# A graph block on one core: the first pass shared out anew among the engines, the node pass written out, and the keys' total summed on VectorE

**Profiler page.** The page is one execution under the profiler, slowest core; times in us unless marked ns, Lnnn a source line. Parts: engine busy times, 40 slices in busy tenths (PEclk is TensorE's granted clock), DMA queues, the critical chain, the costliest instruction groups (busy, mean ns, idle before and its releaser), DMA issues.

```text
span 669.0 us, 15657 instructions
## 1 busy us (share of the span) xinstructions
PE 544.6 (81%) x4555; PEld 465.0 (70%) x4556; DVE 486.7 (73%) x1875; ACT 253.4 (38%) x685; POOL 412.7 (62%) x441
## 2 busy tenths in 40 slices
PE   0008999989999589998989898989898989899820
PEld 0004767758989478887878787878787878788710
DVE  4984667656574487787878787877777787888766
ACT  3494333326767143333333333333333333333302
POOL 7266565646777477776767676767676767670005
PEclk9999999997999899999999999999999999999955
DMA  9256567663555444443444443444344444441006
GB/s 239 79 143 176 157 177 227 188 219 96 165 155 154 116 130 130 128 134 117 127 118 124 120 122 118 125 118 128 118 124 114 126 119 119 118 121 31 1 0 191
DMA packets 58762, 87.18 MB, mean 130 GB/s; under 512 B 13310, under 2 KB 45581, under 8 KB 58702
## 3 DMA queue, kind: packets, MB, share of 16 engines
q0 software_dynamic: 18816, 51.41, 27.4%
q1 hardware_dynamic: 38864, 33.38, 16.7%
q10 hardware_dynamic: 1022, 1.59, 0.8%
HBM read 70.33 MB, written 16.00 MB: 129 GB/s over the span
## 4 chain that ended last, share of the span: by engine, by line
PE 55%; DVE 25%; issue 8%; DVEq 5%; ACT 4%; ACTq 1%; DMA 0%; SPq 0%
PE bank L1428 8%; PE bank L1440 8%; PE bank L1242 8%; PE bank L1409 7%; PE bank L1281 7%; PE bank L1362 3%; DVE work L1025 3%; PE bank L1352 3%; DVE cnt L847 3%; PE bank L1289 2%; DVEq L837 2%; PE bank L1399 2%; PE bank L1246 2%; DVE onehot L832 2%; DVE node_w L1207 1%
## 5 line engine op out<-in xcount | busy, mean ns | idle before, releaser
L498 POOL DMA_INDIRECT rows<-table,src_t x392 | 376.0, 959 | 180.8 <-PE bank L1246 87.1
L1242 PEld LDWEIGHTS bank<-onehot,rows 128*128 128x128 f16 x1568 | 85.1, 99 | 67.4 <-issue 61.2
L1242 PE MATMUL bank<-onehot,rows 128*128 128x96 f16 x1568 | 99.5, 207 | 35.5 <-DVE cnt L847 25.7
L832 DVE TENSOR_SCALAR onehot<-keyrow,key_t 128x96 f16<-128x96 f16 x392 | 89.3, 269 | 52.2 <-issue 19.3
L1409 PE MATMUL bank<-node_w,acc 128*125 128x256 f32 x400 | 97.5, 388 | 0.0
L1428 PE MATMUL bank<-work,node_w 128*128 128x125 f32 x800 | 95.4, 277 | 1.0 <-ACT work L674 1.0
L1428 PEld LDWEIGHTS bank<-work,node_w 128*128 128x128 f32 x800 | 91.4, 192 | 1.6 <-ACT work L674 1.6
L1440 PE MATMUL bank<-node_w,work 128*125 128x256 f32 x400 | 90.6, 379 | 0.8 <-ACT work L689 0.8
L845 DVE TENSOR_TENSOR acc<-bank,acc 128x192 f32 x196 | 69.9, 357 | 20.2 <-PE bank L1246 16.5
L1409 PEld LDWEIGHTS bank<-node_w,acc 128*125 128x125 f32 x400 | 74.3, 191 | 10.5
L1440 PEld LDWEIGHTS bank<-node_w,work 128*125 128x125 f32 x400 | 73.1, 188 | 11.0 <-ACT work L689 1.0
(11 more groups left out here) (226 smaller groups left out, 808.0 us busy)
## 6 DMA issues: line engine op xcount, KB each, us to landing
rows<-table,src_t POOLq DMA_INDIRECT x392
xt_d<-acc SPq DMA_DIRECT2D x25, 125.0 KB
work<-xt_d SPq DMA_DIRECT2D x25, 125.0 KB, 2.9
work<-xn_d SPq DMA_DIRECT2D x24, 128.0 KB
work<-base_d SPq DMA_DIRECT2D x24, 128.0 KB
xn_d<-acc SPq DMA_DIRECT2D x25, 112.0 KB
base_d<-work SPq DMA_DIRECT2D x25, 112.0 KB
out<-node_w SPq DMA_DIRECT2D x5, 560.0 KB
```

Of the source, the lines that this page charges most:

```text
L498: return pool.indirect_dma_start(into, None, table, bass.IndirectOffsetOnAxis(ap=idx, axis=0))
L832: dve.tensor_scalar(onehot[:, span(slots[k], 1), :].rearrange("p o n -> p (o n)"), keyrow[:, :], key_t[:, k, span(g, 1)], None, ALU.is_equ ...
L1242: pe.matmul(bank[b][:, h * WIN:(h + 1) * WIN], rows_k[k][:, part * C + h * P:part * C + (h + 1) * P], hot_k[k], start=k == 0 and part == 0 ...
```

**Timings so far.**

- time, median of 3 runs: 669.95 us (669.37 to 670.07)
- profiled execution: 670.7 us, span 669.0 us
- busy: TensorE, VectorE, ScalarE, GpSimd: 544.6, 486.7, 253.4, 412.7 us
- first pass, 0 to 53 us: the same four: 4.35, 37.52, 33.41, 28.14 us
- keys and values, 53 to 147 us: 91.38, 60.24, 30.61, 56.80 us
- mixing pass, 147 to 217 us: 67.84, 41.55, 46.29, 48.25 us
- node pass, 217 to 632 us: 375.91, 323.45, 138.60, 270.84 us
- selection and output, 632 to 669 us: 5.17, 23.96, 4.50, 8.69 us
- ScalarE's idle time before the second chunk's deviation, at 22.69 us: 10.80 us, ended by VectorE
- ScalarE's last clear of the first pass, at 48.32 us: 4.14 us
- TensorE's idle time before the node pass's first own-part product, at 222.11 us: 2.25 us, ended by the load of its rows

**Reference program.**

```python
def _rgcn(node_features, edge_index, edge_type, rel_weight, root_weight, rgcn_bias):
    src, dst = edge_index[0], edge_index[1]
    out = node_features @ root_weight + rgcn_bias
    for r in range(4):
        trans = node_features @ rel_weight[r]
        mask = edge_type == r
        ssum = segment_sum(where(mask[:, None], trans[src], 0.0), dst)
        cnt = segment_sum(mask, dst)
        out = out + ssum / maximum(cnt, 1.0)[:, None]
    return out

def gnn(x):
    u0 = _rgcn(x, ...)
    a = sigmoid(concatenate([u0, x], axis=1) @ att_weight.T + att_bias)
    return tanh(u0) * a + x * (1.0 - a)

def mix(x):                                  # 8 heads of 32
    q, k, v = split(x @ w_qkv + b_qkv)       # per head
    k, v = ln(k, kln_g, kln_b), ln(v, vln_g, vln_b)
    ret = q @ (k.T @ v / HW) + x             # per head
    return gelu(ret @ w1 + b1) @ w2 + b2 + x

def ffn(x):
    weights = x @ wr + br
    sel = the 1561 nodes of largest weight   # top_k(1562) without the last
    y = gelu(x[sel] @ w1 + b1) @ w2 + b2
    return x.at[sel].add(y * weights[sel])

xn = layernorm(x)
x = x + gnn(xn) + mix(xn)
return x + ffn(layernorm(x))
```

**Change tried.** Four things change. In the first pass the key and value weights are centred by TensorE (turned, multiplied by a centring matrix, with ScalarE copying the results), the bias of keys and values likewise; the accumulator's clearing is shared between ScalarE, one plane after each of five chunks, and VectorE at the start, and other clears move into the second pass. The keys' total is added up tile by tile by VectorE in SBUF, with two one-column products after the last tile, where each tile had two. The first node tile's rows are loaded four stores before the end of the mixing pass. VectorE's node pass is written out, and the six columns of a step are loaded one by one, each between an instruction and the wait for it in the step before, where one instruction loaded six at the head of a step.

```diff
-    def __call__(self, ins):
+    def __call__(self, ins, beside=None):
         self.n += 1
         ins.then_inc(self.sem, 1)
+        if beside is not None:
+            beside()
         self.eng.wait_ge(self.sem, self.start + self.n)
...
+        wqkvT = acc[:, last_plane:last_plane + 1536].rearrange("p (k n) -> p k n", k=6)
+        centering = acc[:, rest_at + 1032:rest_at + 1160]
+        bias_rows = acc[:, rest_at + 1160:rest_at + 1550].rearrange("p (k n) -> p k n", k=6)
...
+        k_total = work[:, 3300:3300 + C]
...
             for i in range(TILES):
                 sp.wait_ge(mixed, i + 1)
                 store_rows(base_d, i, m_out[i % 4], base_stored[i % 4])
-
-            def load_turned(t):
-                sp.dma_start(n_xt.rearrange("p h n -> p (h n)"), tile_of(t, xt_d)).then_inc(n_xt_in, 16)
-
-            load_turned(Tile(None, 0))
-            load_rows(n_xn, Tile(None, 0), xn_d)
+                if i == TILES - 4:
+                    load_turned(Tile(None, 0))
+                    load_rows(n_xn, Tile(None, 0), xn_d)
+
             for k in range(4):
                 sp.wait_ge(base_stored[k], 32 * len(range(k, TILES, 4)))
             load_rows(n_base, Tile(None, 0), base_d)
...
-            pool.memset(cnt[:, :].bitcast(i32), 0).then_inc(cnt_cleared, 1)
+            pool.memset(count_words[:, :, 0:LOW // 2].bitcast(i32), 0).then_inc(cnt_cleared, 1)
...
-            clear(planes[:, 0:RELS, 0:LOW])
+
+            act.activation(small[:, 43:44], eps_col, ACT.Sqrt)
...
-                if c == 3:
+                if c == 0:
+                    act.wait_ge(wkv_turned, 1)
+                    for k in range(3):
+                        last = act.activation(wqkvT[:, 2 * k:2 * k + 2, :].rearrange("p k n -> p (k n)"), bank[1 + k][:, :],
+                                              ACT.Copy)
+                    last.then_inc(wkvt_ready, 1)
+                if c == 1:
+                    act.wait_ge(wkv_centered, 1)
+                    for a in range(2):
+                        last = act.activation(wkv[:, a, :], bank[a][:, :], ACT.Copy)
+                    last.then_inc(wkv_ready, 1)
+                if 0 < c <= CLEARED:
+                    last = clear(planes[:, c - 1:c, 0:LOW])
+                    if c == CLEARED:
+                        last.then_inc(acc_cleared, 1)
+                if c == 4:
                     take_sources()
-                if c == 4:
+                if c == 6:
                     take_bases()
-            clear(planes[:, 0:6, ends_at:NP])
-            clear(planes[:, RELS:2 * RELS, 0:LOW]).then_inc(acc_cleared, 1)
-
-            act.wait_ge(weights_in, 32)
...
+                if 6 <= i < 6 + RELS:
+                    clear(count_words[:, i - 6:i - 5, LOW // 2:NP // 2])
+                if i == 6 + RELS:
+                    clear(planes[:, 0:6, ends_at:NP])
...
+            dve.scalar_tensor_tensor(centering, blocks[:, :], -1.0 / HEADC, ident[:, :], ALU.mult, ALU.add)\
+               .then_inc(centering_ready, 1)
+            dve.memset(planes[:, CLEARED:2 * RELS, 0:LOW], 0.0).then_inc(rest_zeroed, 1)
...
-            def center_weights():
-                dve.wait_ge(weights_in, 32)
-                kv_view = wqkv.rearrange("p a (h t j) -> p a h t j", h=HEADS, t=3)
-                for a in range(2):
-                    for t in range(2):
-                        dve.reduce_sum(means[:, 16 * a + 8 * t:16 * a + 8 * t + 8], kv_view[:, a, :, 1 + t, :], axis=AX.X)
-                for t in range(2):
-                    last = dve.reduce_sum(means[0:PARTS, 32 + 8 * t:40 + 8 * t],
...
+            def take_bias():
+
+                dve.wait_ge(bias_turned, 1)
+                dve.tensor_copy(bias_raw, bank[2][:, 0:6]).then_inc(bias_taken, 1)
+
+            def split_bias():
+
+                dve.wait_ge(bias_turned, 2)
+                link(dve.tensor_copy(bias_left, bank[3][:, 0:6]))
+                link(dve.tensor_copy(bias_hi, bias_left))
+                dve.tensor_copy(bias_rows[:, :, 0], bias_hi)
+                link(dve.tensor_tensor(bias_left, bias_left, bias_hi, ALU.subtract))
+                link(dve.tensor_copy(bias_lo, bias_left))
+                dve.tensor_copy(bias_rows[:, :, 32], bias_lo)
+                dve.tensor_tensor(bias_rows[:, :, 64], bias_left, bias_lo, ALU.subtract).then_inc(bias_split_done, 1)
+
+            def take_bias_parts():
+                dve.wait_ge(bias_turned, 3)
+                to = kv_parts.rearrange("p (t h j) -> p h t j", t=2, h=HEADS)
+                dve.tensor_copy(to[:, 0:5, :, :], bank[3][0:PARTS, 0:480].rearrange("p (h t j) -> p h t j", h=5, t=3)[:, :, 1:3, :])
+                dve.tensor_copy(to[:, 5:8, :, :], bank[2][0:PARTS, 0:288].rearrange("p (h t j) -> p h t j", h=3, t=3)[:, :, 0:2, :])                   .then_inc(bias_parts_in, 1)
...
             take_stats(0)
-            invert_deviation(0)
-            center_weights()
             for c in range(len(CHUNKS)):
                 if c + 1 < len(CHUNKS):
                     take_stats(c + 1)
+                invert_deviation(c)
+                if c > 0:
+                    low_parts(c - 1)
                 if c == 2:
+                    take_bias()
+                if c == 3:
                     group_bases()
-                if c > 0:
-                    invert_deviation(c)
-                    low_parts(c - 1)
+                    split_bias()
                 if c == 4:
+                    take_bias_parts()
+                if c == 6:
                     take_keys()
...
+                if 0 <= i - 2 < TILES:
+                    dve.wait_ge(kvn_done, i - 1)
+                    wait_past(dve, k_totalled, i - 2)
+                    total = k_total[:TOK, :].rearrange("p (k n) -> p k n", k=2)
+                    dve.tensor_tensor(total, total, kvn[:TOK, i % 2, 0:2, 0:P], ALU.add).then_inc(k_totalled, 1)
...
+                    wait_past(dve, k_totalled, i - 2)
                     dve.reciprocal(stats[:TOK, s.b, 32:48], stats[:TOK, s.b, 16:32]).then_inc(kstd_link, 1)
...
-            dve.wait_ge(kv_summed, TILES)
+            dve.wait_ge(kv_summed, TILES + 1)
...
+            columns = {}
+
+            def column_of(t, q):
+
+                g = EARLY + (t.i) * NODE_GROUPS + q
+
+                def load():
+                    if g < GROUPS:
+                        columns[g] = first_columns(g, 1)[0]
+                return load
+
             def combine(t, part, node):
 
                 dve.wait_ge(products_done, t.i * 2 + part + 1)
...
                     dve.wait_ge(own_kept, t.i + 1)
                 for r in (2 * part, 2 * part + 1):
                     node(dve.scalar_tensor_tensor(u[:TOK, 0:C], products(r), inverse[:, r:r + 1], u[:TOK, 0:C], ALU.mult,
-                                                  ALU.add))
+                                                  ALU.add), beside=column_of(t.back(-1), r))
...
-                node(dve.tensor_tensor(th[:TOK, :], th[:TOK, :], n_xn[:TOK, :], ALU.subtract))
+                node(dve.tensor_tensor(th[:TOK, :], th[:TOK, :], n_xn[:TOK, :], ALU.subtract),
+                     beside=column_of(t.back(-1), 4))
                 node(dve.tensor_scalar(ga[:TOK, :], ta[:TOK, :], 0.5, 0.5, ALU.mult, ALU.add))
                 wait_past(dve, base2_done, t.i)
-                node(dve.scalar_tensor_tensor(x1[:TOK, :], th[:TOK, :], ga[:TOK, :], n_base[:TOK, :], ALU.mult, ALU.add))
+                node(dve.scalar_tensor_tensor(x1[:TOK, :], th[:TOK, :], ga[:TOK, :], n_base[:TOK, :], ALU.mult, ALU.add),
+                     beside=column_of(t.back(-1), 5))
...
-                if groups:
-                    cols = first_columns(t.i * NODE_GROUPS + (EARLY - NODE_GROUPS), NODE_GROUPS)
+                if t.i == 1:
+                    for q in range(NODE_GROUPS):
+                        column_of(s, q)()
 
                 def group(q):
                     if groups:
                         g = t.i * NODE_GROUPS + (EARLY - NODE_GROUPS + q)
-                        in_cycle = EARLY - NODE_GROUPS + t.b * NODE_GROUPS + q
-                        if not (t.static and g + 2 >= GROUPS):
-                            hot(g + 2, [(2 * (in_cycle + 2) + k) % SLOTS for k in range(2)])
-                        add(g, in_cycle % 2, cols[q])
+                        if g + 2 < GROUPS:
+                            hot(g + 2, [slot_of(g + 2, k) for k in range(2)])
+                        add(g, g % 2, columns[g])
...
-            steps(dve, node_step, 4, TILES + 1)
+            for i in range(TILES + 1):
+                node_step(Tile(None, i))
...
+            pe.wait_ge(weights_in, 32)
+            for k in range(6):
+                for a in range(2):
+                    last = turn(bank[1 + k // 2][:, k % 2 * C + a * P:k % 2 * C + (a + 1) * P],
+                                wqkv[:, a, k * P:(k + 1) * P], P)
+            last.then_inc(wkv_turned, 1)
+            pe.wait_ge(wkvt_ready, 1)
```

(62 more changed lines are left out.)

**Estimate beforehand.** TensorE and VectorE alternating was taken to bound the node pass, TensorE the keys-and-values pass; savings of 28, 6, 3 and 2 us sum to 39 us, giving 631 us, 8 times in 10 between 620 and 644 us.

**Effect.** The edit saved 4.7% of the run time.

The changed kernel takes 638.47 us, the median of four runs (637.34 to 639.8), against 670.01 us (669.37 to 670.61): a ratio of 0.953, with a 95% interval of 0.9509 to 0.9551. The time lies inside the predicted range; 31.5 us came off where 39 were forecast.

The account below looks back on a forecast made before the run.

Parts of the forecast that it names:

- The main cause, the node pass: Node pass: writing out VectorE's loop of two tiles a turn saves 28 us, from 20 tiles times 1.5 us, about 31 at most.
- The reason given for it: Node pass: VectorE's 1.86 us idle at each loop turn's head is the six-column load and the loop's own bookkeeping.
- What sets the pace afterwards: Node pass: once written out, with loads behind links VectorE waits for anyway, TensorE's own work sets the pace again.
- The first pass: First pass: VectorE loses the centring, ScalarE waits twice for TensorE and clears more between chunks; a gain of 3 us.
- The keys' total: Keys-and-values pass: dropping two one-column products a tile, 0.28 us, is 7 us over 25 tiles, counted as 6 us.
- The early load: Ahead of the node pass: loading the first tile earlier removes most of a 2.25 us wait, 2 us.

**Why the prediction was right in its range, and where it was wrong.**

**The main cause, the node pass: right.** The forecast was that the pass loses 28 us once VectorE's loop of two tiles a turn is written out. The pass went from 389.1 to 362.4 us, 26.7 us of the 33.4 us between the two traces. Two kernels that differ in the loop alone, both with the six columns of a step loaded at its head, took 660.66 us with the loop (one run) and 636.72 us written out, and their passes 385.8 and 362.2 us. In the loop a tile took 16.46 us, written out 15.18 us. VectorE sat idle 1.86 us at the head of each turn, and over the six groups of such a step it took 0.41 to 0.63 us from a group's one-hots to its addition. Written out the head has no idle time, the distance is 0.30 to 0.35 us in five groups of a step, and in the sixth VectorE waits for TensorE. How much of this the jump, the computed addresses and the waits on computed values each cost was not taken apart. That 28 lies so near 26.7 is in part luck: some 3 us were taken off for loads that would show, and none did; the gathers, below, took what is missing. The sum behind it is also loose: 20 times 1.5 us are 30 us and not 31, and its own turns, 16.48 and 14.85 us, differ by 1.63 us.

**The reason given for it: half right.** The forecast put the idle time down to the six-column load as well as to the loop's bookkeeping, and said that spreading the loads would help. For the loop the first part holds: the load stood in the chain of waits once a turn, with 1.41 to 1.44 us. But the loads did not have to be spread. Written out with one load of six columns at the head of each step the kernel took 636.72 us, no slower than 638.47 us with the loads spread: VectorE has some 1.7 us a step in which it waits for TensorE, and a load of up to 1.42 us disappears there. Whether spread loads would have helped inside the loop was not tried.

**What sets the pace afterwards: a step that was missed.** The forecast was that TensorE's own work would set it again. TensorE's turns take 14.93 us in a row of tiles, but GpSimd issues a gather each 1.253 us, and twelve a tile are 15.04 us; with the slower ones among them a gather takes 1.266 us on average and a tile's twelve 15.2 us, and over 19 tiles GpSimd has no gap above 0.3 us between them. The mean turn of the written-out pass is 15.18 us. With one gather in eight left out the turns fell to 14.93 us throughout, the pass lost 5.4 us and the kernel took 631.57 us. The rows for this lay open before the change: each gather took 0.95 us with 0.30 us behind it. The Trainium skill, page "DMA: Bandwidth & Descriptors", section "SWDGE vs HWDGE vs iDMA", says that software on GpSimd computes the descriptors of the transfers that it issues; the trace agrees in that GpSimd itself is busy 0.95 us for each.

**The first pass: the term that failed.** The forecast was a gain of 3 us, from VectorE's freed time. It became 3.9 us longer in the traces (the keys-and-values pass starts at 57.39 us in place of 53.48 us), and with the first pass of before put back the kernel took 633.55 us, 4.9 us less. A gain of 3 us that became a loss of 3.9 us is 6.9 us, more than the 5.6 us by which the forecast sum of 39 us missed the 33.4 us between the two traces; the other terms were off by at most 2 us, on either side. The forecast had seen that ScalarE would wait for TensorE but not priced the products. The 32 centring products took 13.86 us, 0.43 us each. ScalarE waited 10.6 us for them, and VectorE 10.7 us for them and the six bias products behind them. The move itself pays when it takes fewer products: with 12 products of 128 columns in place of the 32 of 32 columns they took 5.16 us, again 0.43 us each, the keys-and-values pass started at 48.41 us and the kernel took 628.84 us.

From 32 to 128 columns the price is thus that of a product, not of its columns. Each product stands in the trace as two matmuls with a weight load of 0.215 us each (13.73 us for 64). In the run with the six-column load at the head of each step the granted clock of this stretch stands at 0.50, which is 1.2 GHz; the trace of the changed kernel has 1.00 for it, with the same durations. In the same run four matmuls of the key-value products, of 512 columns each, took 3.43 us at the head of their stage, which stands at 0.50, and 1.72 us a little later, in a stretch that stands at 1.00; so wider products do cost by their columns, and the lower level doubles the price. The four f32 products of one tile's key-value and key sums in the kernel before, each with weights of its own and at most 129 columns, took 0.88 us at 1.00, 0.22 us each. The Trainium skill, page "TensorE: Matmul & The Clock Gate", section "LDWEIGHTS (loading the stationary operand)", says that a load takes time by its stationary columns, in ns their number divided by 1.2, which is 107 ns for 128 of them. Its page "FP8 and Floating Point Precision", section "TensorE Precision Notes", says that a true f32 product goes through the array four times, so that an estimate by the two pages is 4 x 107 ns, 0.43 us, for a f32 product; the trace agrees where the clock stands at 0.50, with 0.43 us, and not at 1.00, with 0.22 us.

**The keys' total: right, and a little undersized.** The forecast was 6 us, from two products of 0.14 us a tile. The pass became 7.9 us shorter; a tile takes 3.10 us where it took 3.49 us, so that without the two products it is 0.39 us shorter and not 0.28 us. With them put back, and VectorE's sum of the keys left out, the kernel took 644.17 us, 5.7 us more, and the pass was as long as before. VectorE's addition of 0.42 us a tile is nearly off the path: about 0.3 us of all 25 stand in the chain.

**The early load: right in size.** The forecast was 2 us; the stretch from the mixing pass to the node pass's first own-part product went from 58.5 to 56.3 us, and TensorE's wait of 2.25 us for the tile's rows is gone from the trace. It was not tried by itself.

**What to carry to other kernels.**

Before a loop is written out for one engine, add up what each other engine issues in a turn, the gathers among it: here the next limit, GpSimd's gathers, stood 0.25 us a tile above TensorE's, the one that was forecast. Work moved to an engine that seems idle is priced by its instructions there, a weight load for each product, and by who waits for it: 32 narrow products took 13.86 us and 12 wide ones 5.16 us. An instruction that stands in the chain of a loop may cost nothing once its engine has slack in each step, as the load of six columns did here.

**What was not expected of the hardware.**

A f32 product of 32 columns and one of 128 columns took the same 0.43 us in the first pass. Behind the 12 wide products, six products of one column took 1.49 us; behind the 32 narrow ones, 2.72 us. The profile's granted clock for one and the same stretch, with the same durations, stands at 1.00 in one trace and at 0.50 in another, so the durations had to tell which level it was. The row ahead of that stretch is as doubtful: in the trace that shows 0.50, twelve f32 turns of 128 columns before it stand at 1.00 and took 2.82 us, 0.235 us each, while two turns of 125 columns took 0.21 us later on, in a stretch that stands at 1.00.
